# The end of a recurrent kernel: sums and products dealt anew between VectorE and GpSimd, and one projection moved on TensorE

**Profile.** How to read it: one execution, slowest core, us unless ns; L and a number is a source line. 1 busy time by engine, 2 the same in 40 slices (tenths; PEclk the granted TensorE clock), 3 DMA queues, 4 the chain that set the end, 5 groups by cost and what they waited for, 6 DMA issues and landing times.

```text
span 522.6 us, 12113 instructions
## 1 busy us (share of the span) xinstructions
PE 454.4 (87%) x3260; PEld 392.5 (75%) x3260; DVE 486.1 (93%) x3397; ACT 301.6 (58%) x607; POOL 335.7 (64%) x448
## 2 busy tenths in 40 slices
PE   5786689998989898989898999989898989699860
PEld 3545567887878797979787888878787979599860
DVE  2699999999999999999999999999999999984776
ACT  2534555665756656565667566656576565537452
POOL 4687554567676768585776767676767674726754
PEclk9966778999999999999999999999999999989995
DMA  7532100000000000000000000000000000000224
GB/s 238 168 95 81 41 1 1 2 2 2 3 0 3 2 1 1 2 2 1 3 1 2 1 2 3 1 2 1 2 3 1 1 2 2 3 0 1 82 81 161
DMA packets 12866, 13.05 MB, mean 25 GB/s; under 512 B 1152, under 2 KB 12672, under 8 KB 12800
## 3 DMA queue, kind: packets, MB, share of 16 engines
q1 hardware_dynamic: 12800, 12.29, 7.6%
HBM read 8.10 MB, written 4.19 MB: 24 GB/s over the span
## 4 chain that ended last, share of the span: by engine, by line
DVE 81%; PE 5%; issue 4%; DMA 3%; POOL 2%; ACT 2%; SPq 1%; DVEq 0%; POOLq 0%; ACTq 0%
DVE top L514 26%; DVE neg L520 20%; DVE kept L520 19%; DVE negmin L553 8%; DMA xres<-x_dram 3%; PE g_ps L924 2%; DVE st L540 2%; DVE xres L621 2%; DVE rden L569 1%; DVE mv L590 1%; SPq L275 1%; PE c_ps L1072 1%; PE s_ps L924 1%; DVE top L579 1%; DVE st L575 1%
## 5 line engine op out<-in xcount | busy, mean ns | idle before, releaser
L514 DVE MAX8 top<-neg 128x8 f32<-128x77 f32 x1024 | 149.2, 226 | 0.0
L520 DVE MATCH_REPLACE8 neg<-top,neg 128x77 f32<-128x77 f32 x512 | 107.8, 224 | 0.0
L520 DVE MATCH_REPLACE8 kept<-top,neg 128x77 f32<-128x77 f32 x512 | 107.0, 226 | 0.0
L378 POOL TENSOR_TENSOR neg<-neg,negmin 128x1232 f32<-128x1232 f32 x32 | 72.1, 2252 | 7.4 <-DVE negmin L553 7.4
L1042 PE MATMUL c_ps<-vbd,probT 128*128 128x51 f32 (+2 forms) x640 | 76.4, 277 | 0.0
L1042 PEld LDWEIGHTS c_ps<-vbd,probT 128*128 128x128 f32 (+1 forms) x640 | 76.3, 196 | 0.0
L668 ACT ACTIVATE probT<-pt_ps,escale 128x512 f32<-128x512 f32 x64 | 44.5, 699 | 36.5 <-PE pt_ps L886 36.5
L334 POOL TENSOR_SCALAR ve<-mv 128x1 f32<-128x1 f32 x64 | 16.8, 262 | 65.9 <-DVE mv L545 57.4
L352 POOL TENSOR_TENSOR xres<-xres,attn 128x256 f32<-128x256 f32 x32 | 23.5, 735 | 55.3 <-ACT attn L718 55.3
L886 PE MATMUL pt_ps<-ident,kept 128*128 128x128 f32 x320 | 50.5, 286 | 9.7 <-ACT kept L723 5.9
L973 PE MATMUL s_ps<-kbd,qT 64*128 64x154 f32 (+2 forms) x320 | 57.9, 410 | 0.8 <-ACT qT L801 0.8
(11 more groups left out here) (168 smaller groups left out, 1209.3 us busy)
## 6 DMA issues: line engine op xcount, KB each, us to landing
xres<-x_dram SPq DMA_DIRECT2D x16, 256.0 KB, 2.7
out_dram<-xres SPq DMA_DIRECT2D x16, 256.0 KB, 2.2
hpre<-w_ffn_dram SPq DMA_DIRECT2D x1, 2048.0 KB, 8.7
hpre<-w_attn_dram SPq DMA_DIRECT2D x1, 512.0 KB, 4.9
brow<-brows_dram SPq DMA_DIRECT2D x1, 384.0 KB, 4.4
hpre<-ctxT_dram SPq DMA_DIRECT2D x1, 308.0 KB, 3.1
wa<-w_attn_dram SPq DMA_DIRECT2D x1, 256.0 KB, 3.9
wa<-w_attn_dram SPq DMA_DIRECT2D x8, 32.0 KB, 2.8
```

The source lines that it names most:

```text
L378: nc.gpsimd.tensor_tensor(neg[:, v], neg[:, v], negmin[:, v].rearrange("p (h o) -> p h o", o=1) .broadcast_to([P, H, NK]), ALU.add).then_i ...
L514: done = nc.vector.max(top[:, h], neg[:, u, h])
L520: done = nc.vector.match_replace(dst[:, u, h], top[:, h], neg[:, u, h], -BIG)
```

**Starting point.**

| what | value |
|---|---|
| time, median of 3 | 524.41 us |
| the profiled execution: time, span | 524.31 us, 522.6 us |
| busy: DVE, PE, POOL, ACT | 93%, 87%, 64%, 58% of the span |
| last three of 40 slices, DVE busy tenths | 7, 7, 6 |
| the same, POOL | 7, 5, 4 |
| the last slice, DMA | 4 tenths busy, 161 GB/s |
| the output stores | 16 of 256 KB, 2.2 us from issue to landing (median) |

**Computes.**

```python
x = x + tanh(g_xattn) * attention(layernorm(x), ctx)      # top 64 of 77 keys are kept, 16 heads
# then a recurrent layer over the normalized x, as 64 steps of 64 rows
def step(c, xt):
    ft = sigmoid(xt @ wf.T + c @ uf.T + bf)
    it = sigmoid(xt @ wi.T + c @ ui.T + bi)
    gt = tanh(xt @ wc.T + c @ uc.T + bc)
    return ft * c + it * gt
h = tanh(x @ wo.T + c_final @ uo.T + bo)                  # c_final is the same for all steps
x = x + tanh(g_ffn) * h
```

**Patch.** VectorE makes 2 of the 4 sums of block 2 and 3 of block 3 (before: one of each); GpSimd makes the other three. The last product of block 2 and of block 3 goes from VectorE to GpSimd: ScalarE multiplies the tanh by the factor with one more pass, and GpSimd adds it to `xres`. SyncE stores these two behind all others, and its store loop is unrolled. On PE, `out_state(1)` moves from ahead of the last gates' state part to behind it.

```diff
-SHARE = (4, 3, 1, 1)
+SHARE = (4, 3, 2, 3)
+POOL_FINISH = ((2, B - 1), (3, B - 1))
...
+            done = 0
+            for j in range(IB):
                 for b in range(B):
-                    hold(sp, held, fin_in, B * j + b + 1)
...
+                    if (j, b) not in POOL_FINISH:
+                        done += 1
+                        sp.wait_ge(fin_in, done)
+                        store(j, b)
+            for n, (j, b) in enumerate(POOL_FINISH):
+                sp.wait_ge(pool_fin_in, n + 1)
+                store(j, b)
...
             for j in range(2, IB):
                 last_sums(j)
+            for n, (j, b) in enumerate(POOL_FINISH):
+                k = IB * b + j
+                pool.wait_ge(scaled_in, n + 1)
+                nc.gpsimd.tensor_tensor(xres[:, 2 * k:2 * k + 2], xres[:, 2 * k:2 * k + 2], hpre[:, k], ALU.add
+                                        ).then_inc(pool_fin_in, 1)
...
                 for b in range(B):
+                    if (j, b) in POOL_FINISH:
+                        continue
                     k = IB * b + j
                     dve.wait_ge(h_in, B * j + b + 1)
...
                     nc.scalar.activation(hpre[:, IB * b + j], hpre[:, IB * b + j], ACT.Tanh).then_inc(h_in, 1)
+                    if (j, b) in POOL_FINISH:
+                        act.wait_ge(h_in, B * j + b + 1)
+                        nc.scalar.activation(hpre[:, IB * b + j], hpre[:, IB * b + j], ACT.Copy, scale=tg[:, 1:2]
+                                             ).then_inc(scaled_in, 1)
...
             turn_yhat(last_k)
-            out_state(1)
             pe.wait_ge(state_l_in, IT)
             pe.wait_ge(u_in, 1)
             for g in range(3):
...
             done.then_inc(last_parts, 1)
+            out_state(1)
             pe.wait_ge(yT_in, IT)
```

**Outcome.** The edit hardly moved the run time (+0.35%).

The changed kernel takes 526.02 us (median of 20 runs), the kernel before beside it 524.28 us: ratio 1.0035, 95% interval 1.0022 to 1.0047. It is slower by some 1.7 us. One of the changed kernel's 20 runs took 753.52 us, at a granted clock of 0.548, and is not in the ratio.

The account below looks back on a forecast made before the run. The prediction took no single engine as full at the end: three engines run fixed programs and wait for each other. Its terms, +2.2 - 0.3 + 0.8 = +2.7 us, gave 527.1 us, range 525.2 to 528.6.

Parts of the forecast that it names:

- the end stage: Last sums and products: VectorE and GpSimd take turns, so eleven and five operations take 12.6 us instead of 12.9, -0.3 us.
- the tail: Stores after the last products: GpSimd's two products stored behind all others, +1.3 us less some overlap, +0.8 us.
- The move on PE: Last gates: second projection 3.2 us later, ScalarE's tanhs ahead of the gates some 2.2 us later, everything behind +2.2 us.
- one us was to come back on VectorE: Block 1's sums: one of the 3.2 us returns, as GpSimd's state addition no longer collides with the first sum.
- The strongest other side: End stage: no turns, GpSimd's six 1.61 us sums alone pace it; VectorE ends some 4 us earlier, about 522.5 us; faster 0.07.

**Why the prediction was right.**

The kernel became 0.35% slower (526.02 against 524.28 us), and the main cause is the one forecast: on PE the projection of output block 1 now stands behind the state part of the last step's gates, its result comes 3.0 us later, and ScalarE and VectorE, which work their programs in order, have that block's tanhs and products ahead of the last gates and of VectorE's product for the last state. With this move alone the kernel took 526.92 us, 0.49% above the kernel before, and this state product started 2.20 us later, as it does in the full change; with all of the change but this move it took 524.08 us, 0.07% below (interval -0.25 to +0.11%).

The forecast was 527.1 us, 2.7 us more than before; 1.7 us more were measured. Of its three terms one was right and two came out too high, the end stage by 0.24 us and the tail by 0.53.

- **The move on PE, forecast +2.2 us: right.** Measured +2.20 at the state product (15.15 against 12.95 us from a common start). The projection was put 3.2 us later, and 3.0 was measured; one us was to come back on VectorE, and the sums of that block did shrink, by less, from 3.74 to 3.00 us, so that the tanhs end 2.23 us later. These two errors cancel, so the agreement to a hundredth is in part luck; the mechanism is not. The gates' matmuls end 1.35 us earlier (forecast 1.1) and it brings nothing. That the order is the cause was shown by undoing it: with the first gate ahead of the tanhs on ScalarE the state product came to 14.75 us, and with VectorE's four products of block 1 put behind its last sums as well to 12.86. The prediction named ScalarE's order alone; VectorE's is a second holder, hidden behind the first.
- **The end stage, forecast -0.3 us: right in kind, small in size.** From VectorE's first sum of block 2 to its last product, measured -0.54 us (12.39 against 12.93). The engines do take turns: with none of the last eight sums on GpSimd the stage took 10.93 us, with three 11.63, with six 12.93. The prediction took the sums and the products together. Apart, the sums gain 1.30 us, and the two products put on GpSimd, with ScalarE's passes for them, give 0.75 back. The Trainium skill, "SBUF — State Buffer", section "SBUF: two separate sides", says that an operation of VectorE with two inputs in SBUF and one of GpSimd that reads SBUF shut each other out for the whole instruction. The traces agree: GpSimd's sums took 1.61 us each on average beside VectorE, where its state addition, of the same size, took 1.29 in the changed kernel while VectorE was idle; VectorE's bias addition, whose first input comes from PSUM, took 0.69 us with GpSimd at work and 0.68 without.
- **The tail, forecast +0.8 us: the mis-sized term.** From VectorE's last product to the end of the span, measured +0.27. The prediction priced two stores behind the last product at 1.3 us less some overlap, and this cost is there: with the stores put in the order of their products, and nothing else changed, the tail fell by 1.28 us and the kernel took 523.81 us, no slower than before. What it left out is in the diff as well. SyncE's loop of stores is written out, and stores no longer start 0.85 us apart while products end every 0.66. The tail of that kernel, 2.92 us, is 1.01 below the one before; that the loop is worth this much was shown on another version, where writing it out and nothing else took the tail from 4.44 to 3.33 us and the time from 521.84 to 520.52.

Together: +2.20 - 1.30 + 0.75 + 1.28 - 1.01 = +1.92 us. The traces have the same from the common start to the end (35.25 against 33.33 us), and the timed medians show 1.74 of it.

The strongest other side was that the engines don't take turns, that GpSimd's six sums alone pace the end, and that VectorE's part then ends some 4 us earlier (522.5 us). The changed kernel itself rules it out, as does the run with the change's sums alone: with three sums of GpSimd instead of six the stage became 0.54 us shorter in the one and 1.30 in the other, not 4, and a single sum of VectorE took 1.72 us beside GpSimd and 0.63 without it.

**What to carry to other kernels.**

Before work is moved forward on one engine, follow its displaced neighbour through the in-order programs of the others: PE's idle microsecond was filled here, and a result that three engines stood in line for came 3 us late. Two engines that take turns are best counted as one: here moving a sum from GpSimd to VectorE, where it is shorter, paid (with all eight last sums there the stage took 10.93 us, with two of them 12.93), and moving two products the other way cost 0.75 us although VectorE looked full. At the end of a kernel look at the queue that issues the stores: their order (1.28 us here) and the time that a loop needs per store (1.0 to 1.1 us) both stand in the tail.

**What the runs showed of the hardware that was not expected.**

TensorE's clock fell in the changed kernel. These are windows of the kernel before and of the one after (length; busy us and instructions of PE, weight load, VectorE, ScalarE and GpSimd; then the granted clock, DMA share and GB/s):

```profile
504.00:509.00 5.00, 1.70 (x12) 1.50 (x12) 4.06 (x5) 2.30 (x5) 3.21 (x3) 1.00 0.01 2
```

```profile
504.00:509.00 5.00, 2.87 (x12) 2.64 (x12) 4.27 (x5) 1.74 (x3) 2.24 (x2) 0.53 0.01 2
```

After, the last projection runs at about half the clock, 1.2 instead of 2.4 GHz. PE had been idle longer before it, 4.63 us instead of 1.69, and the clock fell in that gap (0.61 from 504.13 to 505.13 us, 0.50 behind it):

```profile
506.13 0.58 PE L946 MATMUL s_ps<-wfh,state_h 128*128 128x256 f32 x1 [4.63 <-DVE state_l L617]
506.51 0.42 PE L946 MATMUL s_ps<-wfh,state_l 128*128 128x256 f32 x1
506.73 0.41 PE L946 MATMUL s_ps<-wfl,state_h 128*128 128x256 f32 x1
```

The length of the gap is not all that decides. With the move alone it was 4.64 us and the projection ran at 0.50; with the first gate ahead of the tanhs on ScalarE besides, 2.73 us and also 0.50; with VectorE's products of block 1 put late as well, 0.86 us and 1.00. But with only the first gate's matmuls moved the gap was 3.02 us, and the projection still began at 1.00 and the clock fell in its course (0.87 on average). What else decides is not shown.

In the changed kernel VectorE is busy with sums until then and the slow projection is hidden (the stage took 12.39 us, and 12.38 at full clock without the move). With the move alone VectorE waits 1.69 us for it instead of 0.46, since the projection takes 2.94 us and not 1.71; the first row is of the kernel before, the second of the move alone:

```profile
506.89 0.69 DVE L608 TENSOR_TENSOR neg<-s_ps,brow 128x512 f32<-128x512 f32 x1 [0.46 <-PE s_ps L924]
```

```profile
509.44 0.69 DVE L608 TENSOR_TENSOR neg<-s_ps,brow 128x512 f32<-128x512 f32 x1 [1.69 <-PE s_ps L924]
```

With the move alone the end stage was 0.22 us longer (13.15 against 12.93): work done earlier on PE left a longer gap behind it.

A loop on SyncE was the other surprise. The issue of a store takes 0.38 us in both forms (0.50 for the last two of the changed kernel), but with register operations and the wait against a register's value around it, stores start 0.85 us apart; written out with constants they start 0.43 and 0.54 us apart when they are all due (519.12, 519.55 and 520.09). Without the loop the stores also landed later, the last one 2.5 to 2.9 us after its issue, where with the loop each took 2.2; so the 1.36 us that the last store came late before the change did not come back in full.
